# Sums of squared keys and softmax denominators: from one-column products to transposes with a free-axis sum

## The diff under test

The sums over partitions by one-column products go. A block of 128 keys is transposed by TensorE into PSUM, four blocks to a bank, and the sum runs along the free axis. For pass 0 and for the first two chunks of every other pass (`early`) the squares are transposed and VectorE sums them (`key_sums`). For the last two chunks of passes 1 to 7, ScalarE makes no squares in front; the keys themselves are transposed within the loop, around score tiles 1 and 2, into the banks of the values, and ScalarE squares and sums them block by block (`key_squares`). VectorE makes the second half of the key variances after its sixth score tile of the loop, and GpSimd takes their norms after seven of its sums. The denominators are transposed, two blocks before and two after the last score tile, summed by VectorE and inverted.

```diff
+def early(n, t):
+
+    return n == 0 or t < 2
+
+
+def reduced(n, t):
+
+    return t + 1 if n == 0 else NC + 2 * (n - 1) + t + 1
+
+
+def squared(n, t):
+
+    return 2 * (n - 1) + t - 1
...
-                    for t in range(NC - 1):
+                    for t in range(NC):
                         key_low(n + 2, t)
                     key_norms(n + 2, 0)
-                    key_low(n + 2, NC - 1)
-                sum_probs(n + 1, range(1, 2))
+                sum_probs(n + 1, range(1, NT // 2))
                 if keys:
                     key_norms(n + 2, 1)
-                sum_probs(n + 1, range(2, NT if n < NG - 2 else NT // 2))
+                if n < NG - 2:
+                    sum_probs(n + 1, range(NT // 2, NT))
                 splits()
...
-                nc.scalar.activation(KH[:, t * GW:(t + 1) * GW], KP[t][:], ACT.Identity, bias=bias)
-                nc.scalar.activation(K2[:, t % 2, :], KP[t][:], ACT.Square, bias=bias).then_inc(k_ready, 1)
+                last = nc.scalar.activation(KH[:, t * GW:(t + 1) * GW], KP[t][:], ACT.Identity, bias=bias)
+                if early(n, t):
+                    last = nc.scalar.activation(K2[:, t % 2, :], KP[t][:], ACT.Square, bias=bias)
+                last.then_inc(k_ready, 1)
+
+            def key_squares(n, t):
+
+                act.wait_ge(k_turned, NC * n + t + 1)
+                for h in range(GH):
+                    last = nc.scalar.activation(K2[:, t % 2, h * P:(h + 1) * P], PR[t - 2][:, h * P:(h + 1) * P], ACT.Square,
+                                                accum_out=kss[:, n % 2, t * GH + h:t * GH + h + 1])
+                last.then_inc(k_squared, 1)
...
+                    exps(n + 1, range(0, 2 if n < 0 else 0))
                     key_chunk(n + 2, 3)
                 fill = NV * (n // 2 + 1) + NV // 2 * (n % 2)
-                after = (0, 0, 2, 3, 4)
+                after = (0, 0, 2, 3, 4) if n >= 0 else (2, 2, 2, 3, 4)
                 for i in range(NV // 2):
                     exps(n + 1, range(after[i], after[i + 1]))
                     if keys and n >= 0:
...
                 exps(n + 1, range(4, 8))
                 if n >= 0:
                     outputs(n)
-                exps(n + 1, range(8, NT))
+                if keys:
+                    exps(n + 1, range(8, 10))
+                    key_squares(n + 2, 2)
+                    exps(n + 1, range(10, 13))
+                    key_squares(n + 2, 3)
+                    exps(n + 1, range(13, NT))
+                else:
+                    exps(n + 1, range(8, NT))
...
+            def key_sums(n, t):
+                dve.wait_ge(k_turned, NC * n + t + 1)
+                nc.vector.reduce_sum(kss[:, n % 2, t * GH:(t + 1) * GH], KT[t % 2][:].rearrange("p (h k) -> p h k", h=GH),
+                                     AX.X).then_inc(k_reduced, 1)
+
             def key_vars(n, i):
-                dve.wait_ge(ksum_done, NC * n + 2 * i + 2)
+                if early(n, 2 * i + 1):
+                    dve.wait_ge(k_reduced, reduced(n, 2 * i + 1))
+                else:
+                    dve.wait_ge(k_squared, squared(n, 2 * i + 1))
                 lo, hi = i * NT // 2, (i + 1) * NT // 2
-                nc.vector.tensor_scalar(kvar[:, n % 2, lo:hi], KS[i][:, lo:hi], 1.0 / P, 1e-6,
+                nc.vector.tensor_scalar(kvar[:, n % 2, lo:hi], kss[:, n % 2, lo:hi], 1.0 / P, 1e-6,
...
-                dve.wait_ge(den_done, n + 1)
-                nc.vector.reciprocal(dsum[:], MISC[:, 0:GH]).then_inc(rden_ready, 1)
+                dve.wait_ge(den_turned, n + 1)
+                nc.vector.reduce_sum(dsum[:], MISC[:].rearrange("p (h k) -> p h k", h=GH), AX.X).then_inc(den_ready, 1)
+                dve.wait_ge(den_ready, n + 1)
+                nc.vector.reciprocal(dsum[:], dsum[:]).then_inc(rden_ready, 1)
...
+                    if n >= 0 and j == 5:
+                        key_vars(n + 1, 1)
...
-                subtract_maxima(n + 1, range(2, 7))
+                subtract_maxima(n + 1, range(2, 4))
                 if n + 2 < NG:
+                    key_sums(n + 2, 0)
+                subtract_maxima(n + 1, range(4, 7))
+                if n + 2 < NG:
+                    key_sums(n + 2, 1)
                     key_vars(n + 2, 0)
-                subtract_maxima(n + 1, range(7, 12))
-                if n + 2 < NG:
-                    key_vars(n + 2, 1)
-                subtract_maxima(n + 1, range(12, NT))
+                subtract_maxima(n + 1, range(7, NT))
...
             context_sum(0, 0)
+            key_sums(0, 0)
+            key_sums(0, 1)
             key_vars(0, 0)
             context_sum(0, 1)
+            key_sums(0, 2)
+            key_sums(0, 3)
             key_vars(0, 1)
...
-            def key_sum(n, j):
-
-                t = j // 4
-                if j % 4 == 0:
+            def key_turn(n, j):
+
+
+                t, h = divmod(j, GH)
+                if h == 0:
                     pe.wait_ge(k_ready, NC * n + t + 1)
-                if j == 0 and n == 1:
+                if h == 0 and not early(n, t):
+                    if n >= 2:
+                        pe.wait_ge(v_ready, NV + NV // 2 * (n - 1))
+                elif h == 0 and t >= 2:
+                    pe.wait_ge(k_reduced, reduced(n, t - 2))
+                elif h == 0 and t == 1 and n:
+                    pe.wait_ge(max_ready, n)
+                elif h == 0 and n == 1:
                     pe.wait_ge(qT_ready, NG)
-                elif j == 0 and n >= 2:
+                elif h == 0 and n:
                     pe.wait_ge(rden_copied, n - 1)
-                elif j == NT // 2 and n:
-                    pe.wait_ge(max_ready, n)
-                last = mm(KS[t // 2][:, j:j + 1], K2[:, t % 2, j % 4 * P:(j % 4 + 1) * P], ones[:, 0:1], start=True, stop=True)
-                if j % 4 == 3:
-                    last.then_inc(ksum_done, 1)
+                dst, src = (KT[t % 2], K2) if early(n, t) else (PR[t - 2], K)
+                last = tr(dst[:, h * P:(h + 1) * P], src[:, t % 2, h * P:(h + 1) * P], ident)
+                if h == GH - 1:
+                    last.then_inc(k_turned, 1)
...
-            def denominator(n, h):
-
-                if h == 0:
-                    pe.wait_ge(kvar_ready, 2 * min(n + 2, NG))
-                    if n < NG - 1:
+            def turn_sums(n, heads):
+
+                for h in heads:
+                    if h == 0 and n < NG - 1:
+                        pe.wait_ge(k_reduced, reduced(n + 1, 0))
                         pe.wait_ge(psum_step, (n + 1) * (NT - 1))
-                    else:
+                    elif h == 0:
+                        pe.wait_ge(rden_copied, n)
                         pe.wait_ge(last_sum, 1)
-                last = mm(MISC[:, h:h + 1], psums[n % 2][:, h * P:(h + 1) * P], ones[:, 0:1], start=True, stop=True)
-                if h == GH - 1:
-                    last.then_inc(den_done, 1)
+                    last = tr(MISC[:, h * P:(h + 1) * P], psums[n % 2][:, h * P:(h + 1) * P], ident)
+                    if h == GH - 1:
+                        last.then_inc(den_turned, 1)
...
+                    if j in (1, 2):
+                        key_turn(n + 1, GH * (j + 1))
+                        key_turn(n + 1, GH * (j + 1) + 1)
                     if j == NT - 1:
-                        denominator(n, 1)
+                        turn_sums(n, range(0, GH // 2))
                     score_tile(n + 1, j)
-                    if j >= NT - 2:
-                        denominator(n, 2 * (j - NT + 2))
+                    if j in (1, 2):
+                        key_turn(n + 1, GH * (j + 1) + 2)
+                        key_turn(n + 1, GH * (j + 1) + 3)
+                turn_sums(n, range(GH // 2, GH))
 
             def after_scores(n, fills):
 
-                key_chunk(n + 2, 0, [0])
-                if n >= 0:
-                    denominator(n, 3)
-                key_chunk(n + 2, 0, [1])
+                key_chunk(n + 2, 0)
                 transpose_maxima(n + 1)
                 key_chunk(n + 2, 1, [0])
                 if n >= 0:
                     spread_reciprocals(n)
                 spread_maxima(n + 1)
                 key_chunk(n + 2, 1, [1])
-                key_chunk(n + 2, 2, sums=range(0, 4))
-                if fills:
-                    key_chunk(n + 2, 3)
-                    for i, f in enumerate(fills):
-                        value_fill(f, n + 2, range(4 * i + 4, 4 * i + 8) if i < 3 else ())
-                else:
-                    key_chunk(n + 2, 3, sums=range(4, NT))
+                key_chunk(n + 2, 2, turns=range(0, GH))
+                key_chunk(n + 2, 3, turns=() if fills else range(GH, 2 * GH))
+                for i, f in enumerate(fills):
+                    value_fill(f, n + 2, range(GH, 2 * GH) if i == 0 else ())
```

More of the change, by code:

```diff
@@ L247, in perceiver @@
         rstd = sb("rstd", 32)
+        kss = sb("kss", 2, NT)
         kvar = sb("kvar", 2, NT)
@@ L275, in perceiver @@
```

(72 more changed lines are left out.)

## The computation

```python
q = (hidden_states @ Wq + bq).reshape(b, s, NH, HD).transpose(0, 2, 1, 3)
k = (encoder_hidden_states @ Wk + bk).reshape(b, se, NKV, HD).transpose(0, 2, 1, 3)
v = (encoder_hidden_states @ Wv + bv).reshape(b, se, NKV, HD).transpose(0, 2, 1, 3)
...
q = _rmsnorm(q, qn_w)   # x * rsqrt(mean(x * x) + eps) * w
k = _rmsnorm(k, kn_w)
...
scores = jnp.einsum('bhsd,bhed->bhse', q, k) * scale
scores = scores + attention_mask[:, None, :, :]
probs = jax.nn.softmax(scores.astype(jnp.float32), axis=-1).astype(q.dtype)
out = jnp.einsum('bhse,bhed->bhsd', probs, v)
```

## The kernel as it stood

| | before |
|---|---|
| median of 3 runs | 720.36 us (718.52 to 724.21) |
| the profiled execution's own time | 717.76 us |
| its span | 716.0 us |
| PE busy | 664.2 us (93%) |
| DVE busy | 476.5 us (67%) |
| POOL busy | 352.1 us (49%) |
| ACT busy | 315.3 us (44%) |
| PE, key sums (L1435), 128 pairs of passes | 35.0 us, mean 217 ns |
| PE, denominators (L1489), 32 pairs of passes | 8.7 us, mean 214 ns |
| PE's share of the chain that ended last | 75% |

### One profiled run, no edit

One profiled execution on the slowest core, in us unless ns is written; L12 is line 12 of the kernel. 1 busy time (PEld: TensorE's weight loads), 2 busy tenths in 40 slices (PEclk: granted clock), 3 DMA queues, 4 the chain that ended last, 5 costly groups with the idle time before them and its releaser, 6 DMA issues.

```text
span 716.0 us, 9641 instructions
## 1 busy us (share of the span) xinstructions
PE 664.2 (93%) x3366; PEld 509.0 (71%) x3366; DVE 476.5 (67%) x825; ACT 315.3 (44%) x633; POOL 352.1 (49%) x244
## 2 busy tenths in 40 slices
PE   6898999999999999999999689899879988999997
PEld 4665567668686776868675368778645668999997
DVE  4378687776868868687778341566575836776764
ACT  3455814728164370724604041255125634555552
POOL 3639786877968486683835030152100303454450
PEclk9999899999999999999999799999999999999999
DMA  9600000001000050000300540700700101445400
GB/s 313 245 1 1 0 1 1 0 1 30 0 1 1 1 199 37 1 0 1 133 0 1 212 184 0 294 0 1 292 16 1 38 4 56 150 155 179 137 11 15
DMA packets 12377, 48.63 MB, mean 68 GB/s; under 512 B 1840, under 2 KB 2224, under 8 KB 11184
## 3 DMA queue, kind: packets, MB, share of 16 engines
q1 hardware_dynamic: 11632, 46.79, 17.6%
q10 hardware_dynamic: 704, 1.32, 0.6%
HBM read 47.84 MB, written 0.26 MB: 67 GB/s over the span
## 4 chain that ended last, share of the span: by engine, by line
PE 75%; DVE 13%; ACT 5%; issue 4%; POOL 1%; DMA 1%; DVEq 0%; SPq 0%; ACTq 0%; POOLq 0%
PE ps L1465 16%; PE ps L1693 6%; PE ps L1695 5%; PE ps L1694 5%; PE ps L1629 4%; PE ps L1452 4%; PE ps L1453 4%; PE ps L1454 4%; PE ps L1415 2%; PE ps L1676 2%; PE ps L1435 2%; PE ps L1380 2%; PE ps L1505 2%; PE ps L1589 1%; PE ps L1385 1%
## 5 line engine op out<-in xcount | busy, mean ns | idle before, releaser
L457 POOL TENSOR_TENSOR psums<-psums,S 128x512 f32<-128x512 f32 x104 | 135.4, 1301 | 14.5 <-ACT S L616 0.5
L1465 PE MATMUL ps<-S,V 128*128 128x512 f32 x256 | 130.7, 602 | 0.0
L932 DVE SCALAR_TENSOR_TENSOR S<-ps,krstd,maskT 128x512 f32<-128x512 f32 x128 | 96.0, 750 | 40.6 <-PE ps L1454 33.5
L1452 PE MATMUL ps<-QH,KH 128*128 128x512 f32 x128 | 97.9, 765 | 0.0
L956 DVE TENSOR_TENSOR S<-S,ps 128x512 f32<-128x512 f32 x128 | 78.9, 681 | 7.1 <-PE ps L1478 7.1
L529 POOL TENSOR_TENSOR guL<-gu,guH 128x1408 fp32r<-128x1408 f32 x16 | 51.5, 3218 | 64.4 <-ACT guH L758 64.4
L922 DVE TENSOR_TENSOR ps<-ps,S 128x512 f32<-128x512 f32 x104 | 71.8, 690 | 0.0
L616 ACT ACTIVATE S<-S 128x512 f32<-128x512 f32 x128 | 70.9, 626 | 1.1 <-DVE S L956 1.1
L441 POOL TENSOR_TENSOR KL<-K,KH 128x512 fp32r<-128x512 f32 x32 | 44.7, 1398 | 38.4 <-ACT K L562 37.8
L1465 PEld LDWEIGHTS ps<-S,V 128*128 128x128 f32 x256 | 47.9, 191 | 16.1 <-issue 6.5
L1241 DVE TENSOR_TENSOR dnL<-dn,dnH 128x768 fp32r<-128x768 f32 (+1 forms) x16 | 37.0, 2311 | 29.2 <-ACT dnH L813 29.2
(11 more groups left out here) (256 smaller groups left out, 1616.3 us busy)
## 6 DMA issues: line engine op xcount, KB each, us to landing
gu<-in_gu SPq DMA_DIRECT2D x16, 704.0 KB, 4.4
w<-in_w SPq DMA_DIRECT2D x1, 4608.0 KB, 13.6
dn<-in_down SPq DMA_DIRECT2D x12, 384.0 KB, 3.2
ctxF<-in_ctxT SPq DMA_DIRECT2D x8, 512.0 KB, 12.0
wo<-in_wo SPq DMA_DIRECT2D x2, 2048.0 KB, 12.7
d<-in_d SPq DMA_DIRECT2D x1, 2304.0 KB, 18.7
wsw<-in_wsw SPq DMA_DIRECT2D x1, 2048.0 KB, 7.4
wq<-in_wq SPq DMA_DIRECT2D x1, 2048.0 KB, 9.3
```

Of the source, the lines that this page charges most:

```text
L457: nc.gpsimd.tensor_tensor(psums[n % 2][:], S[:, 0, :] if j == 1 else psums[n % 2][:], S[:, j, :], ALU.add).then_inc(psum_step, 1)
L932: nc.vector.scalar_tensor_tensor(out=S[:, j, :].rearrange("p (h q) -> p h q", h=GH), in0=SC[j % 3][:].rearrange("p (h q) -> p h q", h=GH), ...
L1452: mm(SC[j % 3][:], KH[:, keys], QH[:], start=True, stop=False)
L1465: last = mm(PO[:], V[n // 2 % 2][:, j, n % 2, :], S[:, j, :], start=(j == 0), stop=(j == NT - 1))
```

## A guess before measuring

TensorE was taken to set the attention loop's pace, busy 42.38 of 43 us. 720.4 - 8.4 (steady heads) - 2.5 (before first loop pass) + 1 (reductions) = 710.5, plus half a microsecond for waits: 711 us, range 705 to 717.5.

## Measured

New time over old: 0.990, so faster.

| | before | after |
|---|---|---|
| median of 5 runs | 718.71 us (717.50 to 724.21) | 712.20 us (706.24 to 714.37) |
| ratio, 95% interval | | 0.990 (0.986 to 0.994) |
| profiled execution, span | 717.76, 716.0 us | 706.24, 704.4 us |
| granted clock in it | 0.979 | 0.985 |

The change makes the kernel 1% faster. The profiled execution after is the shortest of its five: their granted clocks run from 0.974 to 0.985, and span times clock is 693.3 to 694.1 us in all of them. At equal clock the profiles therefore differ by 716.0 x 0.979 - 704.4 x 0.985 = 7.1 us, not 11.6, which fits the medians (6.5 us apart).

What follows compares the result with a forecast made beforehand.

Steps and rivals of the forecast that it cites:

- a saving of 9.4 us from 720.4: Whole kernel: 8.4 us off six steady heads, 2.5 off the head before the first loop pass, about 1 us added.
- A one-column sum holds TensorE 0.14 us and makes the next product 0.08 us longer, 0.22 together: Attention loop, TensorE: old price of a sum; 16 key sums and 4 denominators per head, 20 x 0.22 = 4.4 us.
- A single transpose costs 0.17 us, a pair 0.26: Attention loop, TensorE: new head has 8 singles (1.4 us) and six pairs (1.6 us), 3.0 us in all.
- 1.4 us less in a steady pass: Steady attention head: TensorE's sums at 4.4 us become transposes at 3.0 us, and TensorE time saved is time saved.
- half a microsecond for new waits: Whole kernel: allowance added to the summed 710.5 us, giving the predicted 711 us.
- The same saving in each of six passes: Attention loop: 1.4 us less in each of six steady heads, 8.4 us together.
- its rival: Loop: GpSimd, stopping for key norms, falls 3 us behind; seven stages wait, 21 us, about 731 us; slower: 0.09.
- The pass with the first loop gains 2.5 us: Before the first loop pass: TensorE's 1.12 us wait for ScalarE's squares and 1.47 us of last sums shrink, about 2.5 us.
- VectorE's added reductions fall into gaps: Attention loop, VectorE: its added reductions fit where it waited for key sums, so they cost no time.
- Startup and the last denominators cost about 1 us by VectorE's reductions: Startup and kernel end: four startup reductions and one for the last denominators add together about 1 us.

## Review

### Why the prediction was right, and what it sized wrongly

The kernel got 1.0% faster (712.20 against 718.71 us), and 711 us had been predicted, within 705 to 717.5. The mechanism was the predicted one, but that the time was met to 1.2 us is in part luck: a saving of 9.4 us from 720.4 was predicted, and 6.5 us from 718.7 were measured; three runs of the kernel before gave the first median, five the second. The main cause is the price of one sum on TensorE, which sets the pace in the attention loop: a block summed by a product with a column of ones costs it 0.22 us, a single transpose of the same block 0.115 us, a pair of transposes 0.22. A steady pass, from one transposing of the score maxima to the next on TensorE, falls from 42.87 to 41.40 us. With one-column products back for 12 of the 20 sums of a pass, at the places of the transposes, and all the rest of the change kept, the pass took 42.40 us and the kernel 719.59 against 719.38 before. That the two times agree is in part chance, since this kernel's third pass was 3.1 us longer than before and its steady passes 0.5 us shorter. So 1.00 of the 1.48 us is shown directly; the other eight sums stayed transposes in the loop.

Point by point:

- **A one-column sum holds TensorE 0.14 us and makes the next product 0.08 us longer, 0.22 together: right.** Sum and product together start the next 0.45 us later, a product alone 0.23.
- **A single transpose costs 0.17 us, a pair 0.26: too dear.** The prediction took 0.09 us from the spacing of four in a row and added 0.08 for the product behind. The 0.08 was right (a product behind a transpose lasts 0.48 instead of 0.40 us), but a single transpose lets that product start only 0.03 us later, not 0.09. The distance of two products with and without one between gives 0.115, and 0.22 for a pair. TensorE saves 4.4 - 8 x 0.115 - 6 x 0.22 = 2.2 us per pass instead of 1.4.
- **1.4 us less in a steady pass: met, 1.48, by luck, since two errors cancel.** Of the 2.2 us, about 0.55 came back as longer waits of TensorE, for ScalarE's copy of a value fill (0.51 us, before 0.18) and for the last maximum of VectorE (0.63, before 0.41); the last 0.1 to 0.2 us is not accounted for. The prediction had allowed half a microsecond for new waits in the whole kernel; here it is that much in every pass.
- **The same saving in each of six passes: wrong in two.** Passes are counted from the one with the first loop. Passes three and four changed by +1.93 and -0.65 us instead of -1.5 each, which takes 4.3 us of the gain. The prediction had named the mechanism as its rival, GpSimd stopping in mid-loop for the second half of the key norms, with a price for all passes or none. In fact GpSimd keeps up in the steady passes (TensorE has no wait for it there), but at the end of the first three passes it also splits the context and the weights, 2.4 us each. In pass three these splits had ended just in front of TensorE's use before the change; with TensorE faster and the stop of 2.44 us added, TensorE waited 3.27 us for the weights and then ran at about half clock for some three microseconds. The prediction read one steady stage and took it for all of them. Without the stop pass three took 41.85 us, with a wait of 1.03 us left, and the kernel 705.80; with the stop and with the splits on ScalarE pass three took 41.36 us, and the kernel 706.67. Up to the end of the loop's last full pass these kernels are 2.8 and 3.4 us ahead of the changed one; what their medians are ahead beyond that is for the most part a higher clock in those runs.
- **The pass with the first loop gains 2.5 us: near in size, 3.4, but as a balance of terms that the prediction had not seen.** The wait of 1.12 us for ScalarE and the last sums in front of the loop are gone, as predicted; so are six microseconds at a granted clock of 0.50 that followed them, worth about 3 us. Against this stand new waits of 0.81, 1.29 and 1.13 us for VectorE and GpSimd in the same pass. With all squares made in front again, TensorE waited 2.12 us there and its next products were slow again, but those new waits shrank to 0.62 us, and the pass was only 0.94 us longer.
- **VectorE's added reductions fall into gaps: right.** With four reductions of 0.69 us per pass instead of two, the steady pass was 41.45 us.
- **That the last key chunks went into the loop was no part of the gain.** With all four chunks transposed in front, the kernel took 709.48 us. The move saves 0.9 us in the first pass and brings GpSimd's stop, which costs 2.7 us in the third.
- **Startup and the last denominators cost about 1 us by VectorE's reductions: too little for the startup, whose cause is open.** From the transposes of the last denominators to the spreading of their inverses it is 1.60 us, before 1.22. The first transposing of the maxima, the end of the startup, came 2.4 us late, and the reductions alone do not explain it: with one-column products and copies of columns in their place it still came 1.9 us late. In all five profiles with the change the granted clock was about two thirds between 20 and 25 us, in the one before it was full. The four with transposes in the startup had a second such spell of some four microseconds at about 60 us; the kernel before and the one with the products put back had none. Whether the change causes these spells, no run here tells.

The Trainium skill ("TensorE: Matmul & The Clock Gate", Part 4: PE-mode transpose) gives about 275 ns for a 128 x 128 transpose of bf16 values in one kernel's context; the trace agrees for the instruction, 272 ns at the median, here with 4-byte values. That is not its price: between products it moved the next one by 0.115 us. The same section of the Trainium skill says that the clock gate does not count a transpose as activity in the way of a product. In this kernel the granted clock was 1.00 in a pass with 20 transposes more; but products fill that pass, so no run here tests it.

### What to carry to other kernels

Price a small TensorE operation by how much later the next product starts, not by its duration: a sum by a one-column product cost twice a full transpose (0.22 against 0.115 us), and part of that shows only in the product behind it (0.36 us instead of 0.28). When TensorE becomes faster, check in every stage, and not only in the steady one, which engine has to deliver to it next; here the loop gained 8.1 us up to the last transposing of the maxima and missed another 4.3, because one engine had extra work in the early passes. A stop in mid-loop is free only where its engine has slack up to the next delivery. And before work is moved into a loop, run the kernel without the move: here it won nothing in the steady pass.

### What the runs showed of the hardware

A wait of TensorE can be paid twice. Behind the wait of 3.27 us the granted clock was 0.57 from 198 to 202 us, which means mostly the lower level of 1.2 GHz, and products followed each other by 0.43 instead of 0.23 us; behind a wait of 1.03 us at the same place, without GpSimd's stop in mid-loop, it stayed full. But the length of the wait alone did not decide it. In the kernel before, a wait of 1.12 us at 82.80 us was followed by six microseconds at 0.50; and behind the same wait for VectorE in the startup, 2.01 us before and 2.00 us after, the clock from 58 to 62 us was full before and 0.57 after, as the busy times show in the columns of the earlier trace rows, first before, then after:

```profile
58.00:62.00 4.00, 4.00 (x20) 3.23 (x19) 2.98 (x5) 1.71 (x4) 3.82 (x4) 1.00 0.00 0
58.00:62.00 4.00, 4.00 (x9) 2.34 (x9) 2.44 (x4) 1.42 (x5) 3.82 (x3) 0.57 0.00 0
```

The weight load of a transpose took 140 ns, that of a one-column product 189 ns, with the same 128 x 128 block of 4-byte values.

Executions of one kernel differed by 8 us (706.24 to 714.37) with span times granted clock constant within 0.1% (693.3 to 694.1 us): for differences of a per cent the clock has to be read beside each span.
